# Four PSUM banks that go round between score maxima and jobs, in place of three and one

### What does this kernel compute?

```python
def _L0_attn_ref(query, ...):
    q = _split_heads(query @ q_w.T + q_b, h) / scale
    k = _split_heads(query @ k_w.T + k_b, h)
    v = _split_heads(query @ v_w.T + v_b, h)
    scores = jnp.einsum('bhqd,bhkd->bhqk', q, k)
    attn = jax.nn.softmax(scores.astype(jnp.float32), axis=-1)
    ctx = jnp.einsum('bhqk,bhkd->bhqd', attn, v)
    return ctx.transpose(0, 2, 1, 3).reshape(b, s, d) @ out_w.T + out_b
...
x = x + _layernorm(_L0_attn_ref(_layernorm(x), ...))
x = x + _layernorm(_L0_ffn_ref(_layernorm(x), ...))
```

### What was edited?

The three maximum banks and the job bank become one line of four, kept while the program is written. From the first unit on, a maximum takes the bank at the head of the line and puts it back at the end. A job takes the bank at the head out of the line; it is put at the end again at the start of the next unit that isn't the second half of a job. Each bank remembers the semaphore and count of its last reader, and whoever takes it waits for that. In the last batch, and before the first unit, the three and the one stay apart as they were.

```diff
+        shared_bank = sm_bank + [job_bank]
+        max_bank, job_at = {}, {}
+
+        def bank_of_job(kind, B, i):
+            return shared_bank[job_at.get((kind, B, i), RING)]
...
+            line, last_read, returned, going_round = list(range(RING + 1)), [None] * (RING + 1), [], [False]
+
+            def take_shared(kind, B, i):
+
+                bank = line.pop(0)
+                if last_read[bank]:
+                    pe.wait_ge(*last_read[bank])
+                job_at[kind, B, i], last_read[bank] = bank, (job_read[kind], nth(kind, B, i))
+                returned.append(bank)
+
...
                 n = 32 * S + 4 * kc + i
-                if n >= RING:
-                    pe.wait_ge(smax_read, n - RING + 1)
+                if going_round[0]:
+                    bank = line.pop(0)
+                    line.append(bank)
+                else:
+                    bank = n % RING
+                if last_read[bank]:
+                    pe.wait_ge(*last_read[bank])
+                max_bank[n], last_read[bank] = bank, (smax_read, n + 1)
                 rows = slice(64 * e, 64 * e + 64)
-                mm(sm_bank[n % RING][:, :], q_stack[q][p][rows, tok:tok + CH],
+                mm(shared_bank[bank][:, :], q_stack[q][p][rows, tok:tok + CH],
...
                     if e == 0 and part != 1:
-                        if before:
-                            pe.wait_ge(*before.pop(0))
-                        before.append((job_read[kind], nth(kind, B, i)))
+                        if going_round[0]:
+                            take_shared(kind, B, i)
+                        else:
+                            if before:
+                                pe.wait_ge(*before.pop(0))
+                            before.append((job_read[kind], nth(kind, B, i)))
...
+                job_bank = bank_of_job(kind, B, i)
...
                     with_job = among_scores(u, first, last)
+                    if u == 0 and first:
+                        last_read[RING] = before.pop()
+                        going_round[0] = True
+                    if u == 0 and last:
+                        going_round[0] = False
+                        before.append(last_read[RING])
+                    if returned and not (u in JOBS and JOBS[u][3] == 1):
+                        line.append(returned.pop())
...
                         if u in JOBS and not skipped(JOBS[u], first, last):
-                            job("SH", b, JOBS[u][2])
+                            if going_round[0]:
+                                take_shared("SH", b, JOBS[u][2])
+                                job("SH", b, JOBS[u][2], job_bank=bank_of_job("SH", b, JOBS[u][2]), banks=None)
+                            else:
+                                job("SH", b, JOBS[u][2])
```

More of the change, by code:

```diff
@@ L577, in job @@
             def job(kind, B, i, part=None, job_bank=job_bank, banks=1, before=before):
-                if part != 1:
+                if part != 1 and banks is not None:
                     if len(before) == banks:
@@ L863, in _, with job @@
         def _(act):
-            def job(kind, B, i, job_bank=job_bank):
+            def job(kind, B, i, job_bank=None):
+                job_bank = job_bank or bank_of_job(kind, B, i)
                 act.wait_ge(job_ready[kind], nth(kind, B, i))
@@ L1121, in reduce @@
                     dve.wait_ge(smax_ready, n + 1)
-                    v.reduce_max(score_max[f][:, HC * (2 * p + e) + c, half:half + 1], sm_bank[n % RING][:, :],
+                    v.reduce_max(score_max[f][:, HC * (2 * p + e) + c, half:half + 1], shared_bank[max_bank[n]][:, :],
                                  AX_X).then_inc(smax_read, 1)
```

### What did one profiled run look like?

One profiled execution on the slowest core, in us unless ns is written; L12 is line 12 of the kernel. 1 busy time (PEld: TensorE's weight loads), 2 busy tenths in 40 slices (PEclk: granted clock), 3 DMA queues, 4 the chain that ended last, 5 costly groups with the idle time before them and its releaser, 6 DMA issues.

```text
span 2799.9 us, 49038 instructions
## 1 busy us (share of the span) xinstructions
PE 2667.4 (95%) x17634; PEld 1756.9 (63%) x17634; DVE 2203.5 (79%) x4585; ACT 1628.2 (58%) x3159; POOL 1042.5 (37%) x1057
## 2 busy tenths in 40 slices
PE   5999999999999999999998999999999999999997
PEld 3445444454454444544543488888888888888886
DVE  5798999999999999999999576666666666666654
ACT  1578878878878888788788733333333333333332
POOL 4042563644635626545457453111111111111112
PEclk8899999999999999999999999999999999999999
DMA  5102223223123232320232323223232232222222
GB/s 119 27 28 58 66 72 71 61 66 66 43 66 66 61 71 59 79 66 28 66 80 88 90 69 103 76 72 81 84 84 80 72 82 83 79 71 84 80 72 53
DMA packets 126595, 197.39 MB, mean 70 GB/s; under 512 B 12288, under 2 KB 74768, under 8 KB 124304
## 3 DMA queue, kind: packets, MB, share of 16 engines
q1 hardware_dynamic: 126352, 194.25, 26.7%
HBM read 108.74 MB, written 17.30 MB: 45 GB/s over the span
## 4 chain that ended last, share of the span: by engine, by line
PE 72%; DVE 23%; issue 2%; POOL 1%; ACT 1%; DMA 0%; POOLq 0%; SPq 0%; ACTq 0%; DVEq 0%
DVE score_max L1122 18%; PE y_bank L746 14%; PE g_bank L732 13%; PE u_bank L732 13%; PE o_bank L572 12%; PE sm_bank L562 9%; PE st_bank L549 6%; PE job_bank L664 2%; DVE qk_parts L1144 1%; DVE xT_lo L1140 1%; PE job_bank L687 1%; PE job_bank L700 0%; DVE row_max L1129 0%; POOL x_in L1494 0%; DVE stats L1081 0%
## 5 line engine op out<-in xcount | busy, mean ns | idle before, releaser
L1122 DVE TENSOR_REDUCE score_max<-sm_bank 128x1 f32<-128x512 f32 x2048 | 1278.7, 683 | 96.1 <-PE sm_bank L562 92.1
L1014 ACT ACTIVATE probs<-st_bank 128x512 f32<-128x512 f32 x2023 | 1077.3, 604 | 273.4 <-PE st_bank L549 264.2
L562 PE MATMUL sm_bank<-qk_stack 64*128 64x512 f32 x2048 | 814.7, 459 | 78.6 <-DVE score_max L1122 72.1
L549 PE MATMUL st_bank<-qk_stack 64*128 64x512 f32 x2023 | 744.5, 426 | 1.8 <-ACT probs L1014 1.5
L562 PEld LDWEIGHTS sm_bank<-qk_stack 64*128 64x128 f32 x2048 | 363.0, 187 | 443.4 <-DVE score_max L1122 416.4
L572 PE MATMUL o_bank<-probs,v_quad 128*32 128x512 f32 x4096 | 549.4, 609 | 0.7 <-ACT probs L1014 0.7
L549 PEld LDWEIGHTS st_bank<-qk_stack 64*128 64x128 f32 x2023 | 350.1, 185 | 230.5 <-ACT probs L1014 189.4
L1269 DVE TENSOR_TENSOR h<-gate_act,u_bank 128x512 f32<-128x512 f32 x256 | 176.3, 689 | 311.4 <-ACT gate_act L968 311.3
L968 ACT ACTIVATE gate_act<-g_bank 128x512 f32<-128x512 f32 x272 | 163.0, 599 | 417.2 <-PE u_bank L732 417.1
L979 ACT ACTIVATE h_hi<-h 128x512 fp32r<-128x512 f32 x272 | 172.5, 634 | 325.3 <-DVE h L1272 287.8
L1552 POOL TENSOR_SCALAR f_x_in<-f_x_in,f_mv,f_rstd 128x256 f32<-128x256 f32 x64 | 90.5, 1424 | 616.9 <-DVE f_rstd L1183 616.9
(11 more groups left out here) (216 smaller groups left out, 4354.4 us busy)
## 6 DMA issues: line engine op xcount, KB each, us to landing
cb<-comb_dram SPq DMA_DIRECT2D x256, 256.0 KB, 3.4
qk_stack<-qk_parts SPq DMA_DIRECT2D x180, 256.0 KB, 5.5
x_in<-in_x SPq DMA_DIRECT2D x8, 1024.0 KB, 5.4
o_part<-o_sb SPq DMA_DIRECT2D x64, 128.0 KB, 2.7
sum_part<-o_sb SPq DMA_DIRECT2D x64, 128.0 KB, 2.8
x_res<-in_x SPq DMA_DIRECT2D x16, 512.0 KB, 3.9
x<-x_res SPq DMA_DIRECT2D x16, 512.0 KB, 3.6
f_x_in<-x SPq DMA_DIRECT2D x16, 512.0 KB, 3.9
```

The lines of the kernel that those rows point to most:

```text
L549: mm(bank_of(tile)[:, :], k_stack[q][p][rows, kc * CH:(kc + 1) * CH], q_stack[q][p][rows, f * HALF:(f + 1) * HALF], start=True, stop=True) ...
L562: mm(sm_bank[n % RING][:, :], q_stack[q][p][rows, tok:tok + CH], k_stack[q][p][rows, half * HALF:(half + 1) * HALF], start=True, stop=True ...
L1014: nc.scalar.activation(probs[kc % 2][:, HEAD_AT[j], :], bank_of(4 * U + j)[:, :], ACT.Exp).then_inc(exp_done, 1)
L1122: v.reduce_max(score_max[f][:, HC * (2 * p + e) + c, half:half + 1], sm_bank[n % RING][:, :], AX_X).then_inc(smax_read, 1)
```

### How long did it take before?

| What | Value |
|---|---|
| Time, median of 3 | 2800.32 us (2798.92 to 2801.91) |
| Profiled execution, its own time | 2801.8 us |
| Its span | 2799.9 us |
| TensorE busy, whole span | 2667.4 us (95%) |
| VectorE busy, whole span | 2203.5 us (79%) |
| ScalarE busy, whole span | 1628.2 us (58%) |
| Row maxima on VectorE (2048) | 1278.7 us, 683 ns each |
| Scores for the maxima on TensorE (2048) | 814.7 us, 459 ns each |

### What was expected?

Mutual waiting of VectorE and TensorE was taken as the limit, with ScalarE bounding each boundary's gain; 3.2 us per batch times seven batches gave 22 us and a forecast of 2778 us, range 2762 to 2797 us.

### Did it help?

The kernel needs nearly the same time, 0.23% less.

The changed kernel takes 2794.88 us in the median of 13 runs (2789.12 to 2796.53), the kernel before 2800.32 us in 13 runs beside it (2796.50 to 2806.94). The ratio is 0.9977, with a 95% interval of 0.9970 to 0.9984: faster by 5.4 us, where 22 us were forecast. The profiled execution took 2794.4 us, its span is 2792.5 us.

What follows compares the result with a forecast made beforehand.

Steps and rivals of the forecast that it cites:

- TensorE and VectorE take turns in waiting for each other, and a fourth bank removes TensorE's waits: Attention stage, seven of eight batches: over 1080 us VectorE waits 55.5 us for scores, TensorE 47.0 us for banks.
- A single unit between jobs becomes shorter by up to 0.3 us, bounded by ScalarE: Units without a job: the fourth maximum stops waiting; about 0.3 of 0.40 us idle TensorE returns, bounded by ScalarE's exponential.
- VectorE runs dry in the job units that follow, so it profits from one more maximum in hand, at some 16 boundaries of a batch: Units with a job: VectorE enters with one more maximum; 16 boundaries give 4.8 us a batch at best, 3.2 counted.
- the sum: Attention stage: two thirds of 4.8 us at some 16 boundaries per batch, 3.2 us, times seven batches: 22 us gained.
- A job still leaves the maxima three banks, so its units are not worsened: Units with a job: three banks remain for maxima as before, so no loss was counted there.
- The rival, a maximum that waits behind a late read by ScalarE, 22 us slower: Maxima queued behind jobs: 0.4 us at each of 56 shift jobs adds 22 us, giving 2822 us; chance of slower 0.07.

### Why was the prediction wrong in its size?

The main cause of the measured outcome: the fourth bank ends the mutual waiting of TensorE and VectorE in the stretches of three to six units without a job, where a unit went from 2.74 to 2.60 us. With the bank given to the maxima there alone the kernel took 2792.25 us against 2800.57 us, 0.9971 of the time before. The whole change is worth 10 to 12 us where the clock does not differ: 11.85 us with the one stall of TensorE per batch, at which the clock falls, taken out of both kernels, some 10 us between runs of like mean clock on one chip. About half of that was lost in the measured outcome because TensorE's clock fell to its lower level more often, and 5.4 us stayed, where 22 us were forecast.

- *TensorE and VectorE take turns in waiting for each other, and a fourth bank removes TensorE's waits.* Right. TensorE's idle time on a bank went from 47.0 to 11.1 us in 1080 us of the trace.
- *A single unit between jobs becomes shorter by up to 0.3 us, bounded by ScalarE.* Right for the unit alone: unit 38, the one that had been read, went from 2.85 to 2.60 us, and the weights of its last score tile then waited 0.17 us for ScalarE's exponential.
- *VectorE runs dry in the job units that follow, so it profits from one more maximum in hand, at some 16 boundaries of a batch.* This is the step that failed. After unit 35 VectorE works without a break in both kernels and each of its instructions begins at the same time from the unit's start (2.88 and 2.87, 3.21 and 3.20, 5.60 and 5.60 us); TensorE arrives 0.23 us earlier and waits 0.23 us longer in unit 36. The total of VectorE's waits was right (9.6 us per batch), but half of them lie elsewhere: in units 43 to 53, where all but two units hold a projection, VectorE waited 4.8 us in a batch of the kernel before and 3.6 + 1.2 = 4.8 us in one of the changed kernel. The two free units gained nothing: unit 49 took 2.74 us in both kernels, and unit 46 took 2.95 us in both, as TensorE's wait for a bank there became one for ScalarE's exponential. After units 29, 54 and 60 VectorE had waited 0.22 us in the next job unit and no longer did, and only after the last two did the gain stay, 0.25 and 0.32 us. With the bank given at the single units alone an undisturbed batch gained 0.21 to 0.27 us, where the sum had 3.2 us.
- *A job still leaves the maxima three banks, so its units are not worsened.* Missed by a little. A job may now get a bank that a maximum has just used: in unit 1 the weights of the transpose waited 0.36 us for a maximum's read, which no transpose did in 1080 us of the trace before, and the unit took 2.95 us in place of 2.78 us, where unit 0 ahead of it had gained 0.13 us.
- *The long stretches* were not in the sum at all. They gave 1.2 of the 1.5 us of a batch. I had read the first unit with a wait that I came upon and counted its like; the waits per unit over the whole batch would have shown 0.35 us of TensorE's idle time and 0.26 us of VectorE's in each of units 12 to 14, which is what a further bank could remove there.
- *The clock* was no term of the sum; the one window read before showed it at 1.00. In units 40 to 42 TensorE is idle for 1.1 us before and 1.2 us after, since VectorE has the first steps of a layernorm's inverse square root and a projection to read there. In the profiled execution of the kernel before the clock fell to its lower level there (1.2 of 2.4 GHz) in one of batches 1 to 6, in the changed kernel in four. Two batches with one fall of 3.4 us took 188.1 and 188.0 us, two without 186.5 us: 1.5 us a fall, as much as the change saves in a batch. The Trainium skill, on the page TensorE: Matmul & The Clock Gate, section Terms, puts the penalty at the time spent throttled times the share of the clock that is missing; an estimate by that page of the Trainium skill is 3.4 x 0.5 = 1.7 us, and the trace's 1.5 us is close to it. With the three small instructions that cause the stall moved by three units, the falls in batches 1 to 6 are gone in both kernels and the change is worth 11.85 us (2774.75 against 2786.60 us). Of the 6 us that this is more, some 0.7 us need no clock: the stalled unit 41 itself is 0.11 us longer in the changed kernel, in six batches.
- *The rival, a maximum that waits behind a late read by ScalarE, 22 us slower.* It didn't come. In 1080 us of the changed kernel's trace no wait of TensorE for a bank ends with ScalarE's read of a job; five, 2.1 us in all, end with VectorE's read of a projection. Unit 33, right after such a job, is 0.15 us longer in six batches, but TensorE's wait there ends with a maximum of VectorE.

The lengths of the batches carry the sum. The first batch gained 2.7 us and six more 1.56 us each, 12.1 us. What lies above the undisturbed lengths, nearly all of it in batches with a fall, is 6.6 us in the changed kernel (188.1 + 188.0 + 189.3 + 187.2 - 4 x 186.5) and 1.8 us before (189.6 + 188.4 - 2 x 188.1), 4.8 us more. 12.1 - 4.8 = 7.3 us, and the two spans differ by 7.4 us. (In batch 6 of the changed kernel a fall shows as 0.7 us only, as its unit 32 took 3.04 us where it took 3.87 us in the batches before.) The runs go the same way: among 13 runs of the changed kernel the two with a mean clock of 0.986 took 2789.1 and 2790.3 us, the two with 0.983 took 2795.8 and 2796.3 us. They do not separate the falls at this stall from others: the mean clock counts the last batch too, which the change does not touch, and there both kernels' profiled executions spent 13.7 us at the lower level while that of the kernel with the bank in the long stretches alone spent none and had a last batch 5.0 us shorter.

What stays open is why the changed kernel meets the fall more often. The stall is longer by a tenth of a microsecond only, and the kernel with the bank at the single units alone has much the same stall (unit 41 takes 4.63 us in both) and one fall in six batches, in its one profiled execution. That nearly all falls in these batches begin at the stall and go with it is shown; what else decides whether one comes was not tried.

### What carries over to other kernels?

In this kernel a further buffer paid where the profile shows both engines waiting for each other unit after unit; where one of them works without a break, it only moved the other's wait to the next place. So list the waits of both engines by unit of the schedule before counting boundaries, and take the gain from the stretches where both have idle time. Then look for a third engine that takes the wait over: in unit 46 both had idle time, 0.3 and 0.5 us, and the unit gained nothing, since TensorE waited for ScalarE next. And where a stage runs close to full on TensorE, look at the granted clock around its one long stall: a fall there can cost as much as the change saves in a batch, and removing the stall can be worth more than the buffer (13.97 us here for moving three tiny instructions in the kernel before, most of it the shorter unit 41, 4.52 to 2.85 us in six batches).

### What did the hardware show that was not expected?

The stall itself comes from three instructions on 128x4 numbers. In the kernel before the third of them took 170 ns at best and 1237 ns at worst over 12 of them; the worst stand beside a GpSimd operation of 1.28 us on 128x512 numbers (VectorE from 966.07 to 967.30, GpSimd from 965.99 to 967.27 us). Three units later, where GpSimd waited for their result (52.0 us of such waits in place of 6.9 us over the same stretch), all 12 took 170 to 172 ns. The Trainium skill, on the page SBUF — State Buffer, section Who interferes with whom, describes such a case: VectorE in a two-port mode and GpSimd share a pair of ports, and whoever comes second is held for the other's whole instruction. The two ends, 967.30 and 967.27 us, agree with that, as do the other five of the slow six, each beside the same GpSimd operation on two tensors; that the VectorE instruction ran in such a mode no run here shows. Later in the same trace the measurement differs: beside GpSimd operations of 1.22 us on one 128x256 tensor 42 VectorE instructions of the same shape took 164 to 332 ns and ended 0.4 to 1.0 us before them.
